# Two attention layers over eight images: order of work in the stages that mix two images

### Which function is being tuned?

```python
# layer 0, non-local block (inner width 32)
f = einsum('bcn,bcm->bnm', theta_x, phi_x)          # 4096 x 4096 logits
y = einsum('bnm,bcm->bcn', softmax(f), g_x)
f1 = einsum('bcn,ck->bnk', phi_x, mb)               # bank of 256 keys
y1 = einsum('bnk,ck->bcn', softmax(f1 * 32**-0.5), mb)
x = W_y(y) + x + W_y1(y1)
# layer 1, graph block
f = einsum('bic,bcj->bij', x.T, x)                  # 4096 x 4096 logits
x = softmax(f) @ (x.T @ weight) + x
```

### Which lines change?

Four things are changed. In `graph_last` and in `graph_fill` TensorE issues the projections and the rows of the other image ahead of the step's column matmul, and weighs each tile one step later (the last argument 1 of `step` and `end_step`). VectorE takes the other image's row maxima, then the split of the step, and only then the image's low half and the value conversions. The last group of layer 1 alternates between both column banks (`two_cols`) in place of one; theta's projection, which used the first of these banks, moves to the third row bank. Waits are added that keep the shared banks apart.

```diff
-        theta_ps, phi_ps, v0_ps = col_ps[:, 0, :], acc_ps[0], turn_ps
+        theta_ps, phi_ps, v0_ps = row_ps[:, 2, :], acc_ps[0], turn_ps
...
         def two_cols(b, layer, g):
-            return b == B - 1 if layer == 1 else b == 0 or g == 0
+            return b == B - 1 or g == NG - 1 if layer == 1 else b == 0 or g == 0
...  # TensorE, end_step
                     pe.wait_ge(exp_ready[layer], tile0(b, layer, g) + s + (1 if two_cols(b, layer, at) else 2))
+                    if layer == 1 and b < B - 1 and at == NG - 1 and ahead == T[1] + 1:
+                        pe.wait_ge(exp_ready[0], tile0(b + 2, 0, 0))
...  # project_image, j == 0
                         pe.wait_ge(acc_free[0], n + 1)
+                        if e > 1:
+                            pe.wait_ge(row_free[1], tile0(e - 1, 1, 0) + 2)
...  # rows1, r == 0
                     pe.wait_ge(row_free[1], tile0(b, 1, 0) + 2)
+                    pe.wait_ge(theta_ready, min(group_no(b + 2, 0), group_no(B, 0)))
...  # graph_last
                     kt, c = divmod(u, PER)
+                    if u == 9 and b is not None:
+                        pe.wait_ge(yt_free[1], group_no(b, g) + 1)
+                    if f is not None:
+                        fill0(f, u)
                     if b is not None and u < NC - PER:
-                        step(1, b, g, kt, c, False)
+                        step(1, b, g, kt, c, False, 1)
                     elif b is not None and u < NC:
-                        end_step(1, b, g, u - NC + PER, False, None)
+                        end_step(1, b, g, u - NC + PER, False, None, 1)
...
-                    if u == 9 and b is not None:
-                        pe.wait_ge(yt_free[1], group_no(b, g) + 1)
-                    if f is not None:
-                        fill0(f, u)
...  # graph_fill, beside
-                    for row in ROW1_AT.get(u, ()):
-                        rows1(e, row, two_rows)
+                    if f is None:
+                        for row in ROW1_AT.get(u, ()):
+                            rows1(e, row, two_rows)
...  # graph_fill
                     kt, c = divmod(u, PER)
+                    if f is not None:
+                        for row in ROW1_AT.get(u, ()):
+                            rows1(e, row, two_rows)
                     if f is not None and u < NC - PER:
-                        step(0, f, 0, kt, c, False)
+                        step(0, f, 0, kt, c, False, 1)
...  # VectorE
             def fill0(e, u):
+                for row in ROW_AT.get(u - 8, ()):
+                    rows0(e, row)
+                fill0_rest(e, u)
+
+            def fill0_rest(e, u):
                 if u + 2 in TILE_AT and TILE_AT[u + 2] > 1:
                     image_lo(e, TILE_AT[u + 2])
-                for row in ROW_AT.get(u - 8, ()):
-                    rows0(e, row)
                 if u - 10 in TILE_AT:
                     values(e, 0, TILE_AT[u - 10])
...  # VectorE, graph_last
                     if f is not None:
-                        fill0(f, u)
+                        for row in ROW_AT.get(u - 8, ()):
+                            rows0(f, row)
                     if b is not None and u < NC - PER:
                         step(1, b, g, kt, c, False, "edge")
                     elif b is not None and u < NC:
                         end_step(1, b, g, u - NC + PER, False, "edge")
+                    if f is not None:
+                        fill0_rest(f, u)
```

More of the change, by code:

```diff
@@ L759, in graph_fill @@
                     kt, c = divmod(u, PER)
+                    if f is not None:
+                        for row in ROW1_AT.get(u, ()):
+                            rows1(e, row, two_rows)
                     if f is not None and u < NC - PER:
-                        step(0, f, 0, kt, c, False)
+                        step(0, f, 0, kt, c, False, 1)
                     elif f is not None:
                         end_step(0, f, 0, u - NC + PER, False,
-                                 lambda: turn_maxima_0(f, 1, max_rows_ready[1], group_no(e, 0) + 1))
+                                 lambda: turn_maxima_0(f, 1, max_rows_ready[1], group_no(e, 0) + 1), 1)
                     beside(u)
@@ L1533, in beside @@
                             row_max(e, 1, 0, 0, row, True)
-                    for row in ROW1_AT.get(u, ()):
-                        row_max(e, 1, 0, row // PER, row % PER, two_rows)
+                    if f is None:
+                        for row in ROW1_AT.get(u, ()):
+                            row_max(e, 1, 0, row // PER, row % PER, two_rows)
                     if u - 3 in VALUES1_AT:
```

### What did one profiled run look like?

How to read it: one execution, slowest core, us unless ns; L and a number is a source line. 1 busy time by engine, 2 the same in 40 slices (tenths; PEclk the granted TensorE clock), 3 DMA queues, 4 the chain that set the end, 5 groups by cost and what they waited for, 6 DMA issues and landing times.

```text
span 5480.9 us, 131423 instructions
## 1 busy us (share of the span) xinstructions
PE 4918.6 (90%) x54408; PEld 2978.1 (54%) x54408; DVE 4559.7 (83%) x7688; ACT 3490.5 (64%) x5313; POOL 3463.2 (63%) x3054
## 2 busy tenths in 40 slices
PE   5877999889998899978999789997999979999899
PEld 2443666546665466644666456663566535666466
DVE  7878999789986899878998789987899778997676
ACT  4666666666666666666666666666666666666555
POOL 4666666666666666666666666666666666666433
PEclk8988999989999899999999899998999989999999
DMA  0000000000000000000000000000000000000000
GB/s 21 11 7 1 8 7 7 5 4 7 7 7 5 4 8 6 7 5 4 9 7 8 2 4 9 7 7 3 4 9 7 7 3 3 4 3 5 3 4 5
DMA packets 17187, 34.25 MB, mean 6 GB/s; under 512 B 3600, under 2 KB 4304, under 8 KB 16592
## 3 DMA queue, kind: packets, MB, share of 16 engines
q1 hardware_dynamic: 16592, 25.85, 1.7%
HBM read 17.45 MB, written 8.39 MB: 5 GB/s over the span
## 4 chain that ended last, share of the span: by engine, by line
PE 66%; DVE 25%; ACT 3%; issue 3%; POOL 2%; SPq 0%; DMA 0%; DVEq 0%; ACTq 0%; POOLq 0%
PE acc_ps L409 17%; DVE max_part L1258 10%; PE row_ps L355 7%; PE col_ps L382 7%; PE col_ps L383 7%; PE row_ps L358 7%; PE row_ps L359 7%; PE col_ps L379 6%; DVE w_rest L1290 5%; PE acc_ps L414 2%; PE acc_ps L413 2%; POOL w_rest L1004 2%; DVE max_cols L1280 2%; DVE neg_max L1263 1%; ACT w_exp L793 1%
## 5 line engine op out<-in xcount | busy, mean ns | idle before, releaser
L1004 POOL TENSOR_TENSOR w_rest<-w_exp 128x512 f16<-128x512 f32 x2672 | 3059.0, 1158 | 1796.4 <-ACT w_exp L793 1762.0
L793 ACT ACTIVATE w_exp<-col_ps,scales 128x512 f32<-128x512 f32 x4096 | 2809.4, 687 | 1736.7 <-PE col_ps L383 1119.0
L1258 DVE TENSOR_REDUCE max_part<-row_ps 128x1 f32<-128x512 f32 x4096 | 2720.6, 684 | 738.1 <-PE row_ps L359 448.5
L409 PE MATMUL acc_ps<-v,w_exp 128*128 128x65 f16 (+1 forms) x14336 | 1725.9, 207 | 225.3 <-DVE w_rest L1290 158.8
L409 PE MATMUL acc_ps<-v,w_rest 128*128 128x65 f16 (+1 forms) x14336 | 1712.8, 207 | 0.0
L409 PEld LDWEIGHTS acc_ps<-v,w_exp 128*128 128x128 bf16 x14336 | 1248.1, 99 | 836.4 <-DVE w_rest L1290 265.2
L409 PEld LDWEIGHTS acc_ps<-v,w_rest 128*128 128x128 f16 x14336 | 1199.4, 99 | 443.4 <-issue 30.5
L1290 DVE TENSOR_TENSOR w_rest<-w_exp 128x512 f16<-128x512 f32 x1424 | 1189.3, 838 | 71.3 <-ACT w_exp L793 70.6
L355 PE MATMUL row_ps<-k,q 96*128 96x512 f16 x2048 | 822.8, 405 | 116.8 <-DVE max_part L1258 91.8
L382 PE MATMUL col_ps<-q1a,k1a 128*128 128x512 f16 x2048 | 789.8, 386 | 26.9 <-ACT w_exp L793 26.0
L379 PE MATMUL col_ps<-q,k 98*128 98x512 f16 x2048 | 805.4, 393 | 2.7 <-ACT w_exp L793 2.7
(11 more groups left out here) (157 smaller groups left out, 4719.9 us busy)
## 6 DMA issues: line engine op xcount, KB each, us to landing
x_sb<-x_dram SPq DMA_DIRECT2D x128, 128.0 KB, 2.8
out_dram<-out_sb SPq DMA_DIRECT2D x64, 128.0 KB, 2.4
w_stat<-wstat_dram SPq DMA_DIRECT2D x1, 192.0 KB, 2.5
w_proj<-weights_dram SPq DMA_DIRECT2D x1, 144.0 KB, 2.5
bank<-bank_dram SPq DMA_DIRECT2D x1, 128.0 KB, 2.1
g_bias<-g_bias_dram SPq DMA_DIRECT2D x1, 64.0 KB, 2.2
ident<-ident_dram SPq DMA_DIRECT2D x1, 64.0 KB, 2.2
w_out<-out_w_dram SPq DMA_DIRECT2D x1, 32.0 KB, 2.2
```

Source lines behind the costliest of these rows:

```text
L409: mm = pe.matmul(at, part, values, start=opens, stop=last, skip_group_check=True)
L793: act.activation(w_exp[layer][:, t % PER, :], col_bank_of(layer, t, two_cols(b, layer, g)), ACT.Exp, scale=by).then_inc(exp_ready[layer], 1)
L1004: pool.tensor_tensor(w_rest[layer][:, c, :], w_exp[layer][:, c, :], upper(exp_upper[layer], c, 0, GROUP), ALU.subtract)\
L1258: v.tensor_reduce(max_part[layer][:, i, kt:kt + 1], row_bank_of(layer, i, two), AX_X, ALU.max)\
```

### What were the times without the change?

| | us |
|---|---|
| median of 3 runs | 5462.27 (5459.57 to 5468.29) |
| profiled execution, its own time | 5482.67 |
| its span in the trace | 5480.9 |
| TensorE matmul busy | 4918.6 (90%) |
| VectorE busy | 4559.7 (83%) |
| ScalarE busy | 3490.5 (64%) |
| GpSimd busy | 3463.2 (63%) |
| granted TensorE clock, mean | 0.955 |

### What happened to the run time?

Change in run time: -0.99%.

The changed kernel took 5415.41 us (median of 4 runs, 5398.9 to 5427.47) beside 5460.92 us (median of 4, 5458.18 to 5468.29) before: a ratio of 0.9901, interval 0.9882 to 0.9921.

What follows compares the result with a forecast made beforehand. A chain of waits, with no engine full, was taken to bound both overlap stages. Savings of 60 us (six full `graph_last`), 28 (seven `graph_fill`) and 4 (last `graph_last`) gave 5462 - 92 = 5370 us, range 5300 to 5435.

Steps and rivals of the forecast that it cites:

- the sum: Whole kernel: 60 us from six full `graph_last`, 28 from seven `graph_fill`, 4 from the last `graph_last`; 5462 - 92 = 5370 us.
- its side: Whole kernel: faster, chance 0.86; within 0.2%, 0.08; slower, 0.06.
- The forecast gain: Whole kernel: 92 us in all, in `graph_last` and `graph_fill`, with no work added.
- The step on what cuts the chain: `graph_last`: later weighing gives splits slack, splitting ahead of values shortens TensorE's 15.2 us wait, second bank helps ScalarE's 28.1 us.
- the danger that could make the kernel slower: Both stages: columns wait behind VectorE's maxima, starving ScalarE; 6 us more in each of 13 stages, 5540 us; slower, chance 0.06.
- Ten of 86.0 us a stage: Six full `graph_last` with three images: 10 of 86.0 us saved in each, 60 us.
- VectorE was to be the limit: `graph_last`: VectorE then limits with 59.44 us plus its own waits, so not all waiting comes back.
- 4 us were taken: The lone last `graph_last`, with two images: 4 us saved.
- The forecast's 35 us: The lone last `graph_last`: its length taken as 35 us, holding 28.49 us of matmuls.
- 4 us in each of seven: `graph_fill`: 4 of 73.0 us saved in each of seven stages, 28 us.
- TensorE's wait for GpSimd's splits: `graph_fill`: TensorE idles 6.3 us for these and 4.5 us for row banks; only the first is helped.

### Why the time was as predicted, and the sum behind it was not

**The time and its side were right, at half the forecast gain.** 5370 us were forecast, 5300 to 5435, faster; 5415.41 us were measured, 0.9901 (0.9882 to 0.9921) of before. The forecast gain was 92 us, the medians lie 45.5 us apart, the two profiled executions 63.3. That the time lies in the range doesn't bear out the sum, whose errors partly cancelled: in the profiled executions the six full `graph_last` gave 17.7 us more than forecast and the last one 9.2 more, `graph_fill` gave 29.3 less, and the pair slots, which weren't in the sum, lost 30.1.

**The main cause.** The gain is made in `graph_last` with three images: its six stages fell from 528.8 to 451.1 us. There TensorE and VectorE stood in one chain. TensorE waited before a weighing for VectorE's split (15.2 us in one stage), its next row matmul lay behind that weighing, and VectorE then waited for the row (19.2 us). Putting TensorE's projections and rows ahead of the step, alone in the kernel before, takes the six stages to 459.4 us and the kernel to 5428.44 us, beside 5499.01 us of before (one run each); the wait for VectorE's splits falls from 15.2 to 1.8 us in a stage. VectorE then has its row while TensorE stands: its wait for rows falls from 19.2 to 9.2 us.

Part of the 77.7 us is the clock's. Over the six stages TensorE's idle time fell by 52.5 us (156.8 to 104.3), and its matmuls, the same in number, took 25.2 us less (372.0 to 346.9) as its granted clock, 0.84 to 0.90 in the six stages before, was 0.91 to 0.95 after. Two stages at almost one clock, the first from before and the second from after, still lie 8.8 us apart (length, TensorE's busy time first, granted clock third from the end):

```profile
2376.60:2460.70 84.10, 58.81 (x581) 34.20 (x580) 59.15 (x97) 53.19 (x84) 51.08 (x46) 0.90 0.01 3
```

```profile
1031.00:1106.30 75.30, 58.39 (x581) 35.76 (x580) 59.52 (x97) 52.48 (x83) 51.52 (x46) 0.91 0.01 3
```

So about two thirds of a stage's 12.95 us are waits that ended. That the clock rose because they ended is likely, but no run shows it apart.

**The step on what cuts the chain failed.** The forecast named the late weighing (each tile one step later), the split ahead of the values and the second bank, and saw the rows ahead of the column as the danger that could make the kernel slower. It was the reverse. Undone by themselves in the changed kernel, the late weighing cost 11.6 us over the six stages, the second bank and VectorE's order nothing (450.3 and 449.5 us in place of 451.1). Alone in the kernel before, late weighing brought 44.5 us and VectorE's order 26.7, the rows ahead 69.4. The rows aren't the only way to it: with TensorE's old order, late weighing, VectorE's order and the second bank together reach 454.7 us. Several remedies for one wait are in the change, and each hides what the others are worth. The forecast read who waits for whom, but not what the waiting engine holds back meanwhile, which is where about half of VectorE's 19.2 us came from (9.2 are left with the rows ahead).

**The terms of the sum.** Ten of 86.0 us a stage were taken for the six full stages; it was 12.95 (77.7 / 6). VectorE was to be the limit with 59.44 us of work and its waits; the stage now takes 75.2 us with 59.6 us of VectorE, so no engine fills it yet. For the last `graph_last`, with two images, 4 us were taken, and it gave 13.2. (The forecast's 35 us for it were a window that began 7 us ahead of it; with the maxima behind it, it took 85.8 us.) Nearly all of that is the second bank: put back to one bank alone it took 84.6 us, with two 72.6. Over the eleven traces it took 84.5 to 88.8 us with one bank and 72.6 to 78.4 with two. The bank was the right reason in the one place with no third image, and the wrong one in the six.

**`graph_fill` gave nothing, where 4 us in each of seven were forecast.** TensorE's wait for GpSimd's splits, 6.3 us in one stage, did go. But the chain that ends there now runs more through GpSimd. The shares of the chain in one such stage, before and then after:

```profile
by line: POOL w_rest L1004 12.2%; issue 11.0%; DVE max_part L1258 10.7%; PE row_ps L355 8.4%; PE col_ps L379 5.6%; PE row_ps L358 5.5%; PE row_ps L359 5.4%; POOL q1a L1022 5.0%; PE acc_ps L409 4.4%; ACT w_exp L793 3.3%; DVE v L1253 2.8%; AC
```

```profile
by line: POOL w_rest L1013 16.2%; DVE max_part L1267 8.8%; issue 8.1%; PE row_ps L355 7.4%; POOL k1b L1030 6.7%; POOL q1a L1031 6.7%; PE row_ps L358 6.5%; PE row_ps L359 5.9%; PE col_ps L379 4.5%; PE acc_ps L409 2.9%; ACT w_exp L802 2.6%; A
```

GpSimd's splits and low halves (w_rest, k1b, q1a) make up 29.6% of it in place of 17.2% (k1b is not listed before). Something was gained: over the traces of all eleven kernels, TensorE's idle time in the seven stages is 93 to 98 us in the six kernels with the new order and 102 to 109 in the five with the old one. But TensorE was granted 1.2 GHz for 148 to 186 us of them with the new order, where it was 143 to 159 with the old, and its matmuls took 400 to 413 us in place of 395 to 403. So the stages took 496 to 506 us with the new order and 496 to 509 with the old. Made alone in the kernel before, the new order did not make the kernel faster (ratio 1.0018, 1.0002 to 1.0034). The forecast took a wait that ends for time that is saved: some 10 us of idle time went in place of 28, and the slower matmuls took most of that.

**The pair slots were not in the sum, and cost 30.1 us.** Their matmuls are the same in number and order, and at the full clock they take the same time in both kernels. What changed is how long TensorE was granted 1.2 GHz in them: 46.1 us of the seven runs before, 115.2 us after. Over eleven traces of kernels that differ only in the other stages, the pair slots' time follows that number ("alone" is that part without the rest of the change; "one column bank" and "weighing in its own step" are the whole change without that part):

| kernel | at 1.2 GHz in the pair slots, us | seven runs of pair slots, us |
|---|---|---|
| late weighing alone | 35.4 | 3565.5 |
| before | 46.1 | 3569.7 |
| `graph_last` changed alone | 61.7 | 3579.6 |
| one column bank | 77.7 | 3580.8 |
| `graph_fill` changed alone | 91.5 | 3587.9 |
| VectorE's order alone | 97.4 | 3590.0 |
| whole change | 115.2 | 3599.8 |
| weighing in its own step | 121.6 | 3603.5 |

(Three are not listed: the whole change with VectorE's old order, 63.9 and 3579.9 us; with TensorE's old order, 71.5 and 3583.8; and TensorE's order alone, 80.2 and 3583.7.) From the first to the last line that is 38.0 us for 86.2 us at the lower clock, 0.44 for one. The Trainium skill, "TensorE: Matmul & The Clock Gate", section "Terms", puts the penalty at the throttled time times one minus the granted share, which is half of it at this clock; the rows agree roughly, at 0.44.

That the loss is the clock's is shown. Which part of the change brings it is not. With the new order in `graph_fill` the pair slots of these traces had 63.9 to 121.6 us at 1.2 GHz, with the old one 35.4 to 97.4: the ranges overlap, so the new order isn't needed for such a loss, and one kernel's executions differ among themselves (the changed kernel's four runs had clocks of 0.951 to 0.959 and 5427.47 to 5398.9 us). How much of the 30 us belongs to the change, and how much to where this execution fell, stays open.

### What carries over to other kernels?

When two engines take turns waiting for each other, look at what the waiting engine has queued behind its wait: moving that work ahead of the wait, a matter of order alone, was worth more here than shortening what it waits for. A change that carries several remedies for one wait has to be taken apart both ways, each left out and each alone, since leaving any one out showed almost nothing. Before a small gain is counted, read the granted clock of the stages that were not touched.

### What did the runs show of the hardware that was not expected?

**The clock falls at one and the same lull in one pass and not in another.** In the pair slots it fell at about 68, 142, 218, 292, 364, 439 to 444 and 501 to 512 us after the first column (eleven traces), which is where one slot ends and the next begins, and never at all of them. Windows around 439 us of three such passes, busy TensorE first after the length, granted clock the third number from the end. After, where it fell:

```profile
950.00:955.00 5.00, 3.76 (x45) 2.19 (x42) 3.77 (x10) 2.22 (x5) 3.08 (x3) 0.94 0.00 0
955.00:960.00 5.00, 5.00 (x35) 2.80 (x33) 1.89 (x3) 2.60 (x4) 1.04 (x1) 0.50 0.01 3
```

Before, in a pass where it didn't, and in another where it did:

```profile
957.00:962.00 5.00, 3.76 (x50) 2.30 (x47) 3.77 (x9) 2.44 (x4) 2.95 (x3) 1.00 0.00 0
962.00:967.00 5.00, 4.62 (x68) 2.89 (x66) 2.22 (x4) 4.69 (x9) 2.08 (x2) 1.00 0.01 3
```

```profile
1624.00:1629.00 5.00, 3.76 (x47) 2.35 (x45) 3.77 (x10) 2.42 (x5) 3.10 (x3) 0.96 0.01 2
1629.00:1634.00 5.00, 5.00 (x35) 2.70 (x33) 1.90 (x4) 2.41 (x4) 1.04 (x1) 0.50 0.00 0
```

TensorE was busy 3.76 of 5.00 us in all three, and then ran 35 matmuls at 1.2 GHz in two of them and 68 in the third. The Trainium skill, "TensorE: Matmul & The Clock Gate", section "Part 1: The HAM clock gate (the "warmup" mystery)", says that the chip watches TensorE on a beat that runs freely and doesn't start with the kernel; that agrees with these three. If that is the reason, a change of a few microseconds anywhere ahead can move such a lull into a fall or out of it; no run here tests that by itself.

**One VectorE instruction took 0.294 to 1.253 us.** The subtraction that makes the values' low half (L1253 of before, one shape, both inputs in SBUF), in one stage A:

```profile
L1253 DVE TENSOR_TENSOR v<-v,v x8: 294/1186/1253, 4411.9 to 4465.6; 128x128 f16<-128x128 f32 x8
```

Over the whole trace this shape ran 64 times: the 24 during which no GpSimd subtraction ran took 0.294 to 0.297 us, the 40 others 1.148 us on average. The Trainium skill, "SBUF — State Buffer", section "SBUF: two separate sides", says that VectorE, with two SBUF inputs, and a GpSimd instruction that reads SBUF take turns at a shared pair of ports and that the later one stands for the whole of the other's instruction; the two groups agree with it. No run here took GpSimd's work away to test it.
